# A graph network in one launch: scalar_tensor_tensor for tensor_tensor, the dense third layer split over two phases, gathered rows stored by SyncE

**Profile.** The page is one execution under the profiler, slowest core; times in us unless marked ns, Lnnn a source line. Parts: engine busy times, 40 slices in busy tenths (PEclk is TensorE's granted clock), DMA queues, the critical chain, the costliest instruction groups (busy, mean ns, idle before and its releaser), DMA issues. The chain is left out here.

```text
span 6450.4 us, 77214 instructions
## 1 busy us (share of the span) xinstructions
PE 3278.6 (51%) x14028; PEld 2412.9 (37%) x14028; DVE 3347.6 (52%) x9118; ACT 2385.9 (37%) x7813; POOL 4134.0 (64%) x4005
## 2 busy tenths in 40 slices
PE   1145713474366133335997656397630244665665
PEld 0134402342344122224775444386630123443332
DVE  7454414442147013335996877676940575554544
ACT  0044313321123012223776888333420254654443
POOL 0175745476757566777732877475777377777777
PEclk9999999986555555557998777698865556776876
DMA  0496459833643794223777777597654594333432
GB/s 12 105 251 162 111 106 191 168 89 95 154 107 100 114 133 90 72 71 110 221 221 184 232 228 222 155 299 218 174 123 108 158 279 130 117 108 114 132 110 85
DMA packets 1414679, 944.74 MB, mean 146 GB/s; under 512 B 169250, under 2 KB 1306846, under 8 KB 1414418
## 3 DMA queue, kind: packets, MB, share of 16 engines
q1 hardware_dynamic: 999346, 568.73, 32.8%
q0 software_dynamic: 130384, 219.36, 15.6%
q10 hardware_dynamic: 284816, 155.37, 8.1%
HBM read 536.67 MB, written 457.15 MB: 154 GB/s over the span
## 5 line engine op out<-in xcount | busy, mean ns | idle before, releaser
L124 POOL DMA_INDIRECT att_got<-X1A,coli x392 | 465.2, 1187 | 327.7 <-DMA att_spare<-in_ident 193.9
L124 POOL DMA_INDIRECT n_sum_v<-EW,coli x392 | 388.1, 990 | 319.0 <-issue 112.2
L534 PE MATMUL n_sum_acc<-n_sum_v,n_sum_same 128*128 128x129 f32 x784 | 197.9, 433 | 600.8 <-DMA n_sum_v<-EW,coli 292.4
L124 POOL DMA_INDIRECT e_sum_v<-in_x,coli x196 | 196.5, 1002 | 349.9 <-SPq L485 290.5
L534 PEld LDWEIGHTS n_sum_acc<-n_sum_v,n_sum_same 128*128 128x128 f32 x784 | 171.8, 323 | 626.9 <-issue 468.6
L1866 PE MATMUL att_d_ps_z<-Wzg,att_d_x_t 128*128 128x256 f32 x784 | 289.6, 534 | 213.4 <-DVE att_d_z L1909 110.3
L534 PE MATMUL e_sum_acc<-e_sum_v,e_sum_same 128*128 128x129 f32 x784 | 199.8, 438 | 354.6 <-issue 144.2
L534 PEld LDWEIGHTS e_sum_acc<-e_sum_v,e_sum_same 128*128 128x128 f32 x784 | 175.0, 329 | 380.7 <-issue 356.7
L1866 PEld LDWEIGHTS att_d_ps_z<-Wzg,att_d_x_t 128*128 128x128 f32 x784 | 200.2, 268 | 276.3 <-DVE att_d_z L1909 105.1
L124 POOL DMA_INDIRECT coli<-in_src_list,coli x196 | 245.1, 1250 | 67.9 <-issue 62.6
L124 POOL DMA_INDIRECT gat1sum_kept<-F,coli x196 | 204.4, 1043 | 124.6 <-POOLq L88 65.2
(11 more groups left out here) (463 smaller groups left out, 11606.2 us busy)
## 6 DMA issues: line engine op xcount, KB each, us to landing
X1A<-dense_rows SPq DMA_DIRECT2D x98, 272.0 KB
H<-dense_res SPq DMA_DIRECT2D x98, 264.0 KB
RAW<-gat1sum_sums ACTq DMA_DIRECT2D x49, 520.0 KB
gat1rows_rows<-RAW SPq DMA_DIRECT2D x49, 520.0 KB
RAW<-e_sum_sums ACTq DMA_DIRECT2D x98, 258.0 KB
RAW<-n_sum_sums ACTq DMA_DIRECT2D x98, 258.0 KB
e_sum_krow<-keys SPq DMA_DIRECT2D x98, 256.0 KB
n_sum_krow<-keys SPq DMA_DIRECT2D x98, 256.0 KB
```

Of the source, the lines that this page charges most:

```text
L124: return pool.indirect_dma_start(out, None, table, bass.IndirectOffsetOnAxis(ap=index, axis=0))
L534: m = pe.matmul(self.acc[s % 2][:, u, 0:self.w], self.same[:, s, u, :], self.v[:, s, u, :], start=True, stop=True)
```

**Old kernel.**

- time, median of 3 runs (lowest to highest): 6457.54 us (6450.04 to 6468.08)
- the profiled execution: its time, its span: 6452.17 us, 6450.4 us
- busy: PE, PEld, DVE, ACT, POOL: 51%, 37%, 52%, 37%, 64%
- first to last gather of att1 starts: 3479.5 to 4077.7 us
- first to last gather of att2 starts: 4785.5 to 5029.1 us

**Task.**

```python
x = _layernorm(x + _L0_gnn_ref(...), axis=-1)   # hypergraph convolution, batch norm, once more
x = _layernorm(x + _L1_gnn_ref(...), axis=-1)   # two attention layers, 4 heads and 1 head
x = _layernorm(x + _L2_gnn_ref(...), axis=-1)   # GIN: h = x @ W_pre + b; h_new = relu(relu(agg @ W1 + b1) @ W2 + b2)
x = _layernorm(x + _L3_gnn_ref(...), axis=-1)   # SchNet: messages hn[src] * ef, summed by dst, two linear layers
...
e = leaky_relu(alpha_s[src] + alpha_d[dst], 0.2)
m = segment_max(e, dst); ex = exp(e - m[dst]); alpha = ex / segment_sum(ex, dst)[dst]
out = segment_sum(alpha * h[src], dst) + b
```

**Patch.** Three things are done at once. Almost every large `tensor_tensor` on VectorE whose two operands lie in SBUF becomes a `scalar_tensor_tensor` with the scalar 1.0 (multiply by 1.0, then the old operation). `Dense2` takes a range of groups: groups 0 to 71 run in att1, groups 72 to 97 in att2. There a new function `side_by_side` lays the steps out in rounds: 8 gathered groups and 12 dense groups in a round of att1, 8 and 4 in a round of att2; VectorE takes the terms, and SyncE stores the rows, of gathered groups that are 8 ahead of the round. SyncE issues the stores of the gathered rows (`keep`), which ScalarE issued before. Cut out of the diff below are further replacements of `tensor_tensor` of the same form in the row phases.

```diff
@@ -515,9 +515,9 @@
             q = i * SLOTS + s
             dve.wait_ge(self.keyed[s], (i + 1) * 16)
             dve.wait_ge(self.summed, free(q))
-            dve.tensor_tensor(self.same[:, s], self.krow[:, s].rearrange("p (u e) -> p u e", u=U),
+            dve.scalar_tensor_tensor(self.same[:, s], self.krow[:, s].rearrange("p (u e) -> p u e", u=U), 1.0,
                               self.S.colf[:, key, bass.ds(q * U, U)].unsqueeze(2).to_broadcast([P, U, P]),
-                              ALU.is_equal).then_inc(self.matched, 1)
+                              ALU.mult, ALU.is_equal).then_inc(self.matched, 1)
         return [(1, match)]
 
     def tensor_start(self, pe):
...
@@ -668,6 +668,41 @@
                     step(i * 2 + g // SLOTS, g % SLOTS)
     for q in range(whole * SLOTS, last):
         at(q)
+
+
+def side_by_side(eng, last, steps, per, last_b, steps_b, per_b):
+
+    lead = max([-(-n // per) for n, _ in steps] + [0])
+    lead_b = max([-(-n // per_b) for n, _ in steps_b] + [0])
+
+    def at(r):
+        taken = 0
+        for j in range(per):
+            for n, step in steps:
+                g = r * per + j + n
+                if 0 <= g < last:
+                    step(g // SLOTS, g % SLOTS)
+            while taken < (j + 1) * per_b // per:
+                for n, step in steps_b:
+                    g = r * per_b + taken + n
+                    if 0 <= g < last_b:
+                        step(g // SLOTS, g % SLOTS)
+                taken += 1
+
+    for r in range(-max(lead, lead_b), 0):
+        at(r)
+    whole = min((last - max([n for n, _ in steps] + [0])) // per, (last_b - max([n for n, _ in steps_b] + [0])) // per_b)
+    with eng.Fori(0, whole) as i:
+        taken = 0
+        for j in range(per):
+            for n, step in steps:
+                step(i * (per // SLOTS) + (j + n) // SLOTS, (j + n) % SLOTS)
+            while taken < (j + 1) * per_b // per:
+                for n, step in steps_b:
+                    step(i * (per_b // SLOTS) + (taken + n) // SLOTS, (taken + n) % SLOTS)
+                taken += 1
+    for r in range(whole, max(-(-last // per), -(-last_b // per_b))):
+        at(r)
 
 
 def in_pairs(last, *steps):
...
@@ -1783,13 +1818,13 @@
                 dve.wait_ge(h_ready, done(q))
                 dve.wait_ge(loaded[s], (i + 1) * 16)
                 dve.wait_ge(x_done, free(q))
-                dve.tensor_tensor(z[:, s], res[:, s, :, 0:C], rows[:, s, :, 0:C], ALU.add).then_inc(z_ready, 1)
+                dve.scalar_tensor_tensor(z[:, s], res[:, s, :, 0:C], 1.0, rows[:, s, :, 0:C], ALU.mult, ALU.add).then_inc(z_ready, 1)
 
             def normalize(i, s):
                 q = i * SLOTS + s
                 dve.wait_ge(scale.rstd_ready, done(q))
                 dve.wait_ge(x_stored[s], (i + 1) * 16)
-                dve.tensor_tensor(x2[:, s], z[:, s], scale.of(s), ALU.mult).then_inc(x_done, 1)
+                dve.scalar_tensor_tensor(x2[:, s], z[:, s], 1.0, scale.of(s), ALU.mult, ALU.mult).then_inc(x_done, 1)
 
             pipelined(dve, NODE_GROUPS, [
                 (1, take_product),
...
@@ -1804,8 +1839,10 @@
 class Dense2:
 
 
-    def __init__(self, f, T, S, out):
-        self.T, self.S, self.out = T, S, out
+    def __init__(self, f, T, S, out, first, groups, per, per_b):
+        part = slice(first * U * P, (first + groups) * U * P)
+        self.X2, self.X3, self.out, self.S = T["X2"][part, :], T["X3"][part, :], out[part, :], S
+        self.groups, self.per, self.per_b = groups, per, per_b
         self.x, self.xb, self.z, self.x3, self.w, self.o = (
             f.sb(f"d2_{n}", [P, SLOTS, U, C]) for n in ("x", "xb", "z", "x3", "w", "o"))
         self.x_t = f.sb("d2_x_t", [P, SLOTS, U * P])
...
@@ -1831,12 +1868,12 @@
             q = i * SLOTS + s
             sp.wait_ge(self.xb_ready, free(q))
             sp.wait_ge(self.turned, free(q))
-            sp.dma_start(self.x[:, s], groups_of(self.T["X2"])[q]).then_inc(self.loaded[s], 16)
+            sp.dma_start(self.x[:, s], groups_of(self.X2)[q]).then_inc(self.loaded[s], 16)
 
         def store_x3(i, s):
             q = i * SLOTS + s
             sp.wait_ge(self.x3_ready, done(q))
-            sp.dma_start(groups_of(self.T["X3"])[q], self.x3[:, s]).then_inc(self.x3_stored[s], 16)
+            sp.dma_start(groups_of(self.X3)[q], self.x3[:, s]).then_inc(self.x3_stored[s], 16)
 
         def store_o(i, s):
             q = i * SLOTS + s
...
@@ -1846,8 +1883,8 @@
 
     def finish(self, sp):
         for s in range(SLOTS):
-            sp.wait_ge(self.x3_stored[s], 16 * (stores_of(NODE_GROUPS, s) + 1))
-            sp.wait_ge(self.o_stored[s], 16 * (stores_of(NODE_GROUPS, s) + 1))
+            sp.wait_ge(self.x3_stored[s], 16 * (stores_of(self.groups, s) + 1))
+            sp.wait_ge(self.o_stored[s], 16 * (stores_of(self.groups, s) + 1))
 
     def tensor_steps(self, pe):
         def turn(i, s):
...
@@ -1896,7 +1933,7 @@
             q = i * SLOTS + s
             dve.wait_ge(self.loaded[s], (i + 1) * 16)
             dve.wait_ge(self.z_ready, free(q))
-            dve.tensor_tensor(self.xb[:, s], self.x[:, s], bc_rows(S.betac[:]), ALU.add).then_inc(self.xb_ready, 1)
+            dve.scalar_tensor_tensor(self.xb[:, s], self.x[:, s], 1.0, bc_rows(S.betac[:]), ALU.mult, ALU.add).then_inc(self.xb_ready, 1)
 
         def gain(i, s):
             q = i * SLOTS + s
...
@@ -1914,7 +1951,7 @@
             q = i * SLOTS + s
             dve.wait_ge(self.norm_2.rstd_ready, done(q))
             dve.wait_ge(self.x3_stored[s], (i + 1) * 16)
-            dve.tensor_tensor(self.x3[:, s], self.z[:, s], self.norm_2.of(s), ALU.mult).then_inc(self.x3_ready, 1)
+            dve.scalar_tensor_tensor(self.x3[:, s], self.z[:, s], 1.0, self.norm_2.of(s), ALU.mult, ALU.mult).then_inc(self.x3_ready, 1)
 
         def fourth(i, s):
             q = i * SLOTS + s
...
@@ -1929,7 +1966,7 @@
             q = i * SLOTS + s
             dve.wait_ge(self.norm_3.rstd_ready, done(q))
             dve.wait_ge(self.o_stored[s], (i + 1) * 16)
-            dve.tensor_tensor(self.o[:, s], self.w[:, s], self.norm_3.of(s), ALU.mult).then_inc(self.o_ready, 1)
+            dve.scalar_tensor_tensor(self.o[:, s], self.w[:, s], 1.0, self.norm_3.of(s), ALU.mult, ALU.mult).then_inc(self.o_ready, 1)
 
         return [(4, lambda i, s: self.norm_z.invert(dve, i, s)),
                 (3, lambda i, s: self.norm_2.invert(dve, i, s)),
...
@@ -2098,7 +2135,7 @@
             ])
 
 
-def attention_phase(nc, T, A, S, name, H, table, kept, norm=None, whole=False):
+def attention_phase(nc, T, A, S, name, H, table, kept, norm, whole=False):
 
 
 
...
@@ -2136,14 +2173,14 @@
         carry = f.sb("carry", [HT, 2, H])
         ps_carry = f.ps("ps_carry", [P, 512]) if whole else None
         m = f.sb("m", [P, H, ET])
-        turns = 3
+        turns = 2 if whole else 3
         ps_line = f.ps("ps_line", [P, turns, 512])
         copied = f.sem("copied")
         loaded, stage, turned, turned_back, sent, fetched, exps, carried = (
             f.sem(n) for n in ("loaded", "stage", "turned", "turned_back", "sent", "fetched", "exps", "carried"))
         gathered, stored = f.sems("gathered"), f.sems("stored")
         primed = prime_stores(f, stored, ways, S.ident_dram)
-        norm = norm(f) if norm else None
+        norm = norm(f)
         block = f.block()
         iters = EDGE_GROUPS
         marks = {}
...
@@ -2170,7 +2207,7 @@
                                         got[:, s, k, :, C:C + 2 * H].rearrange("p u k -> p k u"))
                 t.then_inc(copied, 1)
 
-            pipelined(dve, iters, [(0, take_terms)], norm.vector_steps(dve) if norm else ())
+            side_by_side(dve, iters, [(8, take_terms)], norm.per, norm.groups, norm.vector_steps(dve), norm.per_b)
             n = 0
 
             def step(*ins):
...
@@ -2300,8 +2337,7 @@
 
         @block.tensor
         def _(pe):
-            if norm:
-                pipelined(pe, iters, [], norm.tensor_steps(pe))
+            pipelined(pe, norm.groups, norm.tensor_steps(pe))
             def lines_of(h):
                 return terms[:, 0, h, :] if h < H else terms[:, 1, h - H, :]
 
...
@@ -2351,12 +2387,7 @@
         def _(act):
             primed(act)
 
-            def keep(i, s):
-                act.wait_ge(gathered[s], (i + 1) * (16 * ways * U))
-                for k in range(ways):
-                    act.dma_start(groups_of(kept[k])[i * SLOTS + s], got[:, s, k, :, 0:C]).then_inc(stored[s], 16)
-
-            pipelined(act, iters, [(0, keep)], norm.scalar_steps(act) if norm else ())
+            pipelined(act, norm.groups, norm.scalar_steps(act))
             act.wait_ge(stage, marks["logits"])
             act.activation(t1[:], t1[:], ACT.Exp).then_inc(exps, 1)
             act.activation(t2[:], t2[:], ACT.Exp).then_inc(exps, 1)
...
@@ -2371,9 +2402,14 @@
                              .to_broadcast([HT, ET])).then_inc(loaded, 16)
```

(43 more changed lines are left out.)

**Predicted.** The prediction took GpSimd's stream of gathers to set the end in att1 and att2. Its terms, -52 + 40 + 15 + 20 - 15 - 10, gave -2 us: 6455 us, between 6390 and 6505 us.

**Effect.** Change in run time: +0.4%.

The changed kernel takes 6481.9 us (median of 6 runs, 6468.52 to 6489.96), the kernel before 6452.42 us beside it (median of 6, 6442.76 to 6468.08): a ratio of 1.004, 95% interval 1.003 to 1.0051. It is slower by about 0.4%, 29.5 us. The profiled executions span 6481.2 and 6450.4 us, 30.8 us apart, so the two traces show the whole difference.

The account below looks back on a forecast made before the run.

Parts of the forecast that it names:

- att1, time inside gathers: In att1, 62 dense groups still overlapping the gathers would hold them 0.7 us each, 43 us for 95: 52 us less.
- att1, waits and steps between gathers: In att1, 10 of the 16.5 us of waits go, as stores no longer stand behind ScalarE's work.
- att1, tail after the last gather: In att1, eight or nine dense groups left after the last gather, at about 5 us each: 40 us back.
- att2, stream of gathers: In att2, 22 dense groups at 0.7 us of hold each add 15 us.
- att2, tail: In att2, a tail of about 20 us is added.
- all other phases: Outside att1 and att2, phases gain about 15 us on back-to-back operations.
- the step that failed: Dense2 beside gathers: the new form lets a gather in between two operations, leaving about 0.7 us a dense group, an estimate.

**Why the prediction was wrong.**

The prediction was 6455 us, no real change, with 0.28 for slower; measured were 29.5 us more. Below, a phase's stream is the time from its first to its last gather, and its tail the time from there to GpSimd's first transfer of the next phase. Term by term, in us, against the two traces:

| term | forecast | measured |
|---|---|---|
| att1, time inside gathers | -52 | -38.8 |
| att1, waits and steps between gathers | -10 | -15.8 |
| att1, tail after the last gather | +40 | +46.8 |
| att2, stream of gathers | +15 | +22.8 |
| att2, tail | +20 | +16.5 |
| all other phases | -15 | -0.6 |
| sum | -2 | +30.9 |

The largest misses, 14 and 13 us, are those of the other phases and of the time inside att1's gathers, and both go back to the step that failed, below.

**Main cause of the outcome.** In the changed kernel the dense groups lag eight gathered groups behind: VectorE takes the terms, and SyncE stores the rows, of gathered group g beside the dense work that belongs to group g - 8. In att1 the stream of gathers became 54.6 us shorter, because only 72 dense groups of 98 stand beside it, but 46.8 us came back after the last gather, when ten dense groups had still to be finished with GpSimd idle. So att1 gained only 7.8 us, while att2, which now carries 26 dense groups, took 39.3 us more. With the lag at zero in att1 alone, the tail was 66.4 instead of 112.9 us, the phase 26.4 us shorter and the kernel at 1.0007 of the kernel before (0.9998 to 1.0017) instead of 1.004 (1.003 to 1.0051).

**What the split itself does.** With no lag in att1, that phase with 26 dense groups fewer takes 664.3 - 630.1 = 34 us less than before, 29 of them inside gathers (435.8 against 465.2 us), and att2 takes 39 us more: no gain, even without the lag in att1. The 34 us are those of the split together with the new order of steps and SyncE's stores, which no run takes apart. Of the 39 us, about 17 are longer gathers (202.3 against 185.1 us busy), 6 are a wait for stores, and 16.5 are tail. Without dense work in att2 the tail was 87.5 us instead of 101.7, so some 14 of the 16.5 us are dense groups being finished. With the lag kept and all 98 dense groups in att1, the kernel took 1.0076 (1.0058 to 1.0093) of the kernel before: the tail of att1 was then 144.9 us, so the lag costs time without the split too, and more. With no lag in att2 either, the phase took 47 us more than before, since the gathers then waited 30 us near the start. GpSimd gathered without real pauses in att2 before (185.1 us busy and about 59 us of 0.30 us steps between gathers, in a stream of 243.6 us), so nothing there was free for dense work that holds gathers.

**The step that failed: that the new form would let a gather in between two operations.** The prediction saw rightly that a scalar_tensor_tensor with two SBUF operands stretches a gather as a tensor_tensor does, but then expected the new form to let a gather in between two operations that follow at once. It gave no row for that, and counted on 0.7 us instead of 1.0 us of hold for a dense group and on 15 us gained in the other phases. In the changed kernel, att1:

```profile
3779.82 0.68 DVE L1969 SCALAR_TENSOR_TENSOR att_d_o<-att_d_w,att_rstd 128x512 f32<-128x512 f32 x1
...
3780.04 1.89 POOL L124 DMA_INDIRECT att_got<-X1A,coli  x1 [0.30 <-issue]
...
3780.43 0.68 DVE L1936 SCALAR_TENSOR_TENSOR att_d_xb<-att_d_x,betac 128x512 f32<-128x512 f32 x1
```

The gather begins 0.22 us into the first operation and ends 0.82 us after the second: held over both, as it was with the old form. The traces have such a gather, begun in the first of these two operations, 62 times in the changed kernel's att1: 61 ended 0.81 to 0.83 us after the second operation, and one, begun in the last 0.2 us of the first, got in between. In the kernel before it was held over both in all 82 cases. The hold for each of the 62 dense groups beside the gathers is 392 x (1.088 - 0.945) / 62 = 0.90 us, against 0.97 us for 98 groups before; the fall of the mean from 1187 to 1088 ns comes mostly from there being fewer such groups. With every tensor_tensor put back, the mean was 1079 ns and the kernel 1.0044 (1.0027 to 1.0061) of the kernel before: the new form was worth nothing that can be measured. Of the 15 us in the other phases 0.6 us came, in sum. Stretches outside the two attention phases differ by up to 7 us between the two profiles. From the first gather of GIN to that of SchNet it took 538.8 us before and 531.2 us in the changed kernel, but 532.5 us with the old form put back, so the form is not the reason; what is stays open.

**The tail of att1: right in mechanism, a little small.** Eight or nine groups at 5 us were forecast, 40 us; 46.8 were measured, for eight whole groups and parts of two more. att2's tail was forecast at 20 and measured at 16.5 us, its stream at +15 and measured at +22.8 us, 6 of that being a wait for stores that the sum had not.

**SyncE for ScalarE: the term came true, but not for the reason given.** The sum took away 10 us of the gathers' waits for the stores of gathered rows to DRAM (the tensor XD), as the stores would no longer stand behind ScalarE's work. In the kernel before, these waits were one of 15.0 us, at the 33rd gather, when the four slots had been filled for the first time, and five ordinary steps of 0.30 us:

```profile
3534.44 0.94 POOL L124 DMA_INDIRECT att_got<-X1A,coli  x1 [14.98 <-DMA XD<-att_got]
```

In the changed kernel it is gone. With ScalarE issuing the stores in the same rounds it was gone as well, so the engine is not what removed it. With all 98 dense groups in att1 (two to a gathered group, as before) and the lag kept it was gone too, so it was not the smaller share of dense groups either. With the lag at zero in att1, the 33rd gather waited 10.0 us for the take of the terms instead. So what the lag costs at the end it saves in part at the start.

**Holds are the price of dense work beside gathers.** With the three large operations cut to one column, the gathers of att1 took 950 ns instead of 1088 and the stream 490.7 us. The Trainium skill, page "SBUF — State Buffer", section "Who interferes with whom", says that a VectorE instruction with two SBUF inputs contends with a GpSimd instruction that reads SBUF. The traces agree, with 1088 against 950 ns, and show the hold for both forms of the operation; which of a gather's own accesses is held back, no run here shows.

**What to carry to other kernels.**

When two streams of work run side by side on in-order engines, ask at both ends what is left of one when the other is done: a lag of n groups is n groups of work in the tail, and no lag is the filling time at the front, if the buffers do not cover it. Choose the lag for each phase by how long its ring of buffers lasts. Here zero was better with 8 gathers to a slot (630.1 against 656.5 us, and the whole kernel faster); with 4 to a slot the phase was shorter with a lag of eight (368.1 against 375.9 us in one trace each, which the times of the whole kernels do not confirm). Work moved from one phase to another is only worth moving if the other has time that nothing uses.

**What the runs showed of the hardware.**

- A gather of 128 rows takes 0.94 us of GpSimd (the median in both attention phases), and 0.30 us pass until the next. A VectorE operation on two SBUF operands holds it back; two large ones back to back hold it over both, in either form (1.95 us with the old form, 1.89 us with the new). In a row of small pieces it gets in earlier. Of the changed kernel's gathers in att1, 49 began in a 128x128 piece of `att_d_w` that another followed at once, and none of them took more than 1.09 us; why small pieces differ from large ones stays open. Beside the four pieces of `att_d_w` that start at 3796.65 us, a gather that begins 0.15 us later took 1.02 us:

```profile
3796.65 1.13 DVE L1961 SCALAR_TENSOR_TENSOR att_d_w<-att_d_z,att_rstd,c 128x128 f32<-128x128 f32 x4
3796.80 1.02 POOL L124 DMA_INDIRECT att_got<-X1A,coli  x1 [0.30 <-issue]
```

- VectorE itself lost nothing: the 128x512 operation `att_d_o` took 681 ns in the mean of 62 beside gathers and 682 ns in the mean of 10 in the tail without them.
